# The last pair of heads on its way to the experts: two token tiles one behind the other

### What is the reference?

```python
x = x + tanh(g_xattn) * attention(layernorm(x), ctx, ctx, wq, bq, ..., wo, bo)      # 16 heads of 16
x = x + tanh(g_ffn)   * experts(layernorm(x), Wr, br, W1, b1, W2, b2)

# attention: softmax(q k^T / 4) v over up to 1601 context rows, then cv @ wo + bo
# experts:
gates = entmax_bisect(xt @ Wr + br)                       # 8 experts, alpha 1.5
h = relu(einsum('td,edf->etf', xt, W1) + b1[:, None, :])  # d 256, f 1024
y = einsum('etf,efd->etd', h, W2) + b2[:, None, :]
out = einsum('etd,te->td', y, gates)
```

### Which lines change?

`divide_last` no longer makes the high parts: ScalarE does, one half of 128 tokens after each two divisions. VectorE makes the low parts by halves. The two token tiles' sums lie in banks 2 and 3 in place of one bank, and each tile has a projection, statistics, an epsilon addition and a power on GpSimd of its own. Tile 0's turned rows go to bank 0 and are split by one instruction of each engine; tile 1's go to banks 1 and 7, and VectorE makes one of their two high parts. The pad matmuls are 2, 2, 13, 4 and 2 in place of 2, 4, 26 and 4, in bank 4 in place of 3.

```diff
--- before.py
+++ after.py
@@ -260,6 +260,11 @@
         def slot_needs(item):
             return pos_of[item] - 1
 
+        def last_rows_of_attn():
+            w = HG * DK
+            n = (NG - 1) % GK
+            return slice(w * n, w * n + w)
         def sums_and_values(item, w):
 
             sums, values = (1, 0) if item[0] == "last" else ((0, 1), (2, 0))[item[1]]
@@ -276,6 +281,16 @@
         def exps_before(gs):
 
             return HG * (gs - 1) if gs > (NG - 1) * STEPS else HG * gs - 1
+        HALVES = ST
+        def x2_rows(i):
+            return bank[2 + i][:, 0:D]
+        def turned(i, k):
+            return (bank[0][:, 128 * k:128 * k + 128], bank[(1, 7)[k]][:, 0:128])[i]
 
         def x_part(part):
 
@@ -317,7 +332,7 @@
         NH = E * FT
         LAG = 3
 
-        WARM_START, WARM_KEYS, WARM_COPY, WARM_TURN, WARM_NORM, WARM_SPLIT = 78, 12, 2, 4, 26, 4
+        WARM_START, WARM_KEYS, WARM_COPY, WARM_TURN, WARM_NORM, WARM_HALF, WARM_SPLIT = 78, 12, 2, 2, 13, 4, 2
         ROUTE_AT = 5
         GATE_STEPS = 22
         ROOT_STEP = 11
@@ -503,7 +518,10 @@
                 eng.wait_ge(S_("x_hi"), 1)
                 eng.tensor_tensor(x_part(xT_lo), xn[:, :, :].rearrange("p i d -> p (i d)"),
                                   x_part(xT_hi).bitcast(fp32), ALU.subtract).then_inc(S_("x_split"), 1)
-                inverse_deviation(1)
+                for i in range(ST):
+                    eng.wait_ge(S_("var2_made"), i + 1)
+                    eng.tensor_tensor(rstd[:, i:i + 1], vpe[:, i:i + 1], neg_half[:, i:i + 1], ALU.pow)\
+                       .then_inc(S_("rstd2_made"), 1)
                 eng.wait_ge(S_("gate_consts"), 3 + E)
                 eng.wait_ge(S_("gate_step"), ROOT_STEP)
                 eng.tensor_tensor(root[:, :, :], z2[:, :, :], half_c[:, :, :], ALU.pow).then_inc(S_("root_made"), 1)
@@ -603,11 +621,21 @@
                             piece += 1
                 copy_output(NG - 1)
 
-                for k in range(KT):
-                    eng.wait_ge(S_("y_turned"), k + 1)
-                    eng.activation(xT_hi[:, k, :], bank[k][:, 0:S], ACT.Copy).then_inc(S_("y_hi"), 1)
-                eng.activation(x_sb[:, :, :].rearrange("p i d -> p (i d)"), bank[2], ACT.Copy).then_inc(S_("x2_made"), 1)
+                rows = last_rows_of_attn()
+                for i in range(HALVES):
+                    eng.wait_ge(S_("o_divided"), KT + GP // HALVES * (i + 1))
+                    eng.activation(aT_hi[rows, KT - 1, 128 * i:128 * i + 128], divided[rows, 128 * i:128 * i + 128],
+                                   ACT.Identity, bias=bias_g[rows, KT - 1:KT]).then_inc(S_("last_hi"), 1)
+                eng.wait_ge(S_("y_turned"), 1)
+                eng.activation(xT_hi[:, :, 0:128], bank[0][:, 0:KT * 128].rearrange("p (k s) -> p k s", k=KT),
+                               ACT.Copy).then_inc(S_("y_hi"), 1)
+                eng.wait_ge(S_("y_turned"), 2)
+                eng.activation(xT_hi[:, 0, 128:256], turned(1, 0), ACT.Copy).then_inc(S_("y_hi"), 1)
+                eng.activation(x_sb[:, :, :],
+                               psum[:, 1024:2048].rearrange("p (i c) -> p i c", i=ST)[:, :, 0:D], ACT.Copy)\
+                   .then_inc(S_("x2_made"), 1)
 
                 def keep(e):
 
@@ -634,26 +662,35 @@
 
             @block.vector
             def _(eng):
-                def rows_of(n, i):
-                    return bank[2][:, D * i:D * i + D] if n else x_sb[:, i, :]
-                def row_stats(n):
+                def row_stats():
                     for i in range(ST):
-                        last = eng.bn_stats(stats[:, i, :], rows_of(n, i))
+                        last = eng.bn_stats(stats[:, i, :], x_sb[:, i, :])
                     last.then_inc(S_("bn_made"), 1)
-                    eng.wait_ge(S_("bn_made"), n + 1)
+                    eng.wait_ge(S_("bn_made"), 1)
                     for i in range(ST):
                         last = eng.bn_aggr(mv[:, i, :], stats[:, i, :])
                     last.then_inc(S_("stats_made"), 1)
-                    eng.wait_ge(S_("stats_made"), n + 1)
+                    eng.wait_ge(S_("stats_made"), 1)
                     eng.tensor_scalar(vpe[:, :], mv[:, :, 1], EPS, None, ALU.add).then_inc(S_("var_made"), 1)
 
-                def normalise(n):
-                    eng.wait_ge(S_("rstd_made"), n + 1)
+                def normalise():
+                    eng.wait_ge(S_("rstd_made"), 1)
                     for i in range(ST):
-                        eng.tensor_scalar(xn[:, i, :], rows_of(n, i), mv[:, i, 0:1], rstd[:, i:i + 1],
+                        eng.tensor_scalar(xn[:, i, :], x_sb[:, i, :], mv[:, i, 0:1], rstd[:, i:i + 1],
                                           ALU.subtract, ALU.mult).then_inc(S_("xn_made"), 1)
+                def second_stats(i):
+                    eng.wait_ge(S_("o_projected"), i + 1)
+                    eng.bn_stats(stats[:, i, :], x2_rows(i)).then_inc(S_("bn2_made"), 1)
+                    eng.wait_ge(S_("bn2_made"), i + 1)
+                    eng.bn_aggr(mv[:, i, :], stats[:, i, :]).then_inc(S_("stats2_made"), 1)
+                    eng.wait_ge(S_("stats2_made"), i + 1)
+                    eng.tensor_scalar(vpe[:, i:i + 1], mv[:, i, 1:2], EPS, None, ALU.add).then_inc(S_("var2_made"), 1)
+                def second_norm(i):
+                    eng.wait_ge(S_("rstd2_made"), i + 1)
+                    eng.tensor_scalar(xn[:, i, :], x2_rows(i), mv[:, i, 0:1], rstd[:, i:i + 1],
+                                      ALU.subtract, ALU.mult).then_inc(S_("xn_made"), 1)
 
                 def low_part(job):
                     src = ring_bank(job)
@@ -682,8 +719,8 @@
                     eng.tensor_copy(cT_hi[:, :, chunk(c)], raw_chunk(c)).then_inc(S_(f"c_hi{c}"), 1)
 
                 eng.wait_ge(S_("x_in"), 16)
-                row_stats(0)
-                normalise(0)
+                row_stats()
+                normalise()
                 ctx_lo(eng, 0)
                 eng.wait_ge(S_("wk_hi"), 1)
                 eng.tensor_tensor(w_lo["k"][:, :, :], w_raw["k"][:, :, :], w_hi["k"][:, :, :].bitcast(fp32),
@@ -773,7 +810,7 @@
                 def divide_last(g):
                     item = ("last", g)
                     w = HG * DK
-                    rows = slice(w * (g % GK), w * (g % GK) + w)
+                    rows = last_rows_of_attn()
                     eng.wait_ge(S_("sums_made"), KT + 1)
                     sums, values = sums_and_values(item, QUARTER)
                     eng.reciprocal(rec[:, 0:QUARTER], sums).then_inc(S_("rec_made"), 1)
@@ -785,10 +822,12 @@
                                                  values[of, :], tg[of, 0:1], rec[of, 0:QUARTER],
                                                  ALU.mult, ALU.mult)\
                            .then_inc(S_("o_divided"), 1)
-                    eng.wait_ge(S_("o_divided"), KT + GP)
-                    parts_of_attn(KT - 1, rows)
-                    eng.wait_ge(S_("attn_hi"), KT + 1)
-                    low_of_attn(KT - 1, rows)
+                    for i in range(HALVES):
+                        eng.wait_ge(S_("last_hi"), i + 1)
+                        of = slice(128 * i, 128 * i + 128)
+                        eng.scalar_tensor_tensor(aT_lo[rows, KT - 1, of], divided[rows, of], bias_g[rows, KT - 1:KT],
+                                                 aT_hi[rows, KT - 1, of].bitcast(fp32), ALU.add, ALU.subtract)\
+                           .then_inc(S_("last_lo"), 1)
 
                 def maximum_at(g, u):
                     maximum(*units(g, u, u + 1)[0][1:])
@@ -823,13 +862,21 @@
                     READ[kind](*more)
 
 
-                eng.wait_ge(S_("o_projected"), 1)
-                row_stats(1)
-                normalise(1)
-                for k in range(KT):
-                    eng.wait_ge(S_("y_hi"), k + 1)
-                    eng.tensor_tensor(xT_lo[:, k, :], bank[k][:, 0:S], xT_hi[:, k, :].bitcast(fp32), ALU.subtract)\
-                       .then_inc(S_("y_lo"), 1)
+                for i in range(ST):
+                    second_stats(i)
+                for i in range(ST):
+                    second_norm(i)
+                eng.wait_ge(S_("y_hi"), 1)
+                eng.tensor_tensor(xT_lo[:, :, 0:128], bank[0][:, 0:KT * 128].rearrange("p (k s) -> p k s", k=KT),
+                                  xT_hi[:, :, 0:128].bitcast(fp32), ALU.subtract).then_inc(S_("y_lo"), 1)
+                eng.wait_ge(S_("y_turned"), 3)
+                eng.tensor_copy(xT_hi[:, 1, 128:256], turned(1, 1)).then_inc(S_("y_hi_end"), 1)
+                eng.wait_ge(S_("y_hi"), 2)
+                eng.tensor_tensor(xT_lo[:, 0, 128:256], turned(1, 0), xT_hi[:, 0, 128:256].bitcast(fp32),
+                                  ALU.subtract).then_inc(S_("y_lo"), 1)
+                eng.wait_ge(S_("y_hi_end"), 1)
```

(56 more changed lines are left out.)

### What does the profiler show before the change?

One profiled execution on the slowest core, in us unless ns is written; L12 is line 12 of the kernel. 1 busy time (PEld: TensorE's weight loads), 2 busy tenths in 40 slices (PEclk: granted clock), 3 DMA queues, 4 the chain that ended last, 5 costly groups with the idle time before them and its releaser, 6 DMA issues.

```text
span 210.8 us, 4871 instructions; the slowest of 8 cores (210.4 to 210.8 us)
## 1 busy us (share of the span) xinstructions
PE 204.4 (97%) x1882; PEld 163.1 (77%) x1882; DVE 165.6 (79%) x329; ACT 149.2 (71%) x311; POOL 37.7 (18%) x57
## 2 busy tenths in 40 slices
PE   8999998999999999999999999999999999999993
PEld 8998876445554545544479999998999999999993
DVE  2596898889999899976854889887898788978552
ACT  2464425888889999898803978985888888888440
POOL 8127970000002350517001003100000000000000
PEclk9999999999999999999999999999999999999999
DMA  6973375739920006004100066655156655000001
GB/s 139 268 231 122 120 296 225 297 129 260 317 98 3 0 3 199 5 0 131 72 0 3 0 205 201 199 199 196 44 188 202 199 190 188 0 3 0 0 3 50
DMA packets 7079, 26.27 MB, mean 125 GB/s; under 512 B 1384, under 2 KB 3312, under 8 KB 5008
## 3 DMA queue, kind: packets, MB, share of 16 engines
q1 hardware_dynamic: 7056, 25.96, 37.8%
HBM read 19.98 MB, written 0.26 MB: 96 GB/s over the span
## 4 chain that ended last, share of the span: by engine, by line
PE 90%; ACT 5%; DVE 3%; issue 1%; DVEq 0%
PE psum L1274 22%; PE psum L1294 21%; PE psum L1197 13%; PE psum L1011 9%; PE psum L1073 7%; PE psum L1184 7%; PE psum L1004 5%; ACT prob L593 3%; DVE mx L721 1%; PE psum L1088 1%; ACT o_sb L583 1%; PE psum L1141 1%; PE psum L1103 1%; DVE divided L784 1%; PE psum L1324 1%
## 5 line engine op out<-in xcount | busy, mean ns | idle before, releaser
L721 DVE TENSOR_REDUCE mx<-psum 128x2 f32<-128x800 f32 (+2 forms) x64 | 61.5, 990 | 7.2 <-PE psum L1073 6.7
L593 ACT ACTIVATE prob<-psum 128x512 f32<-128x512 f32 (+1 forms) x112 | 57.3, 570 | 10.1 <-PE psum L1184 7.7
L838 DVE TENSOR_TENSOR w_lo<-w_raw,w_hi 128x512 fp32r<-128x512 f32 x56 | 38.5, 688 | 11.8 <-ACT w_hi L577 11.7
L577 ACT ACTIVATE w_hi<-w_raw 128x512 fp32r<-128x512 f32 x64 | 40.4, 631 | 0.0
L1294 PE MATMUL psum<-w_hi,h_hi 128*128 128x256 f32 x128 | 36.1, 282 | 0.0
L1294 PE MATMUL psum<-w_hi,h_lo 128*128 128x256 f32 x128 | 35.9, 281 | 0.0
L1294 PE MATMUL psum<-w_lo,h_hi 128*128 128x256 f32 x128 | 35.8, 280 | 0.0
L1197 PE MATMUL psum<-prob,v_sb 128*17 128x256 f32 (+1 forms) x416 | 35.1, 385 | 0.5
L1274 PE MATMUL psum<-xT_hi,w_hi 128*128 128x256 f32 x128 | 33.2, 281 | 0.0
L628 ACT ACTIVATE r_sb<-psum,cols_c 128x256 f32<-128x256 f32 x64 | 30.3, 473 | 4.2 <-PE psum L1274 3.0
L1274 PE MATMUL psum<-xT_hi,w_lo 128*128 128x256 f32 x128 | 32.9, 280 | 0.0
(11 more groups left out here) (166 smaller groups left out, 272.7 us busy)
## 6 DMA issues: line engine op xcount, KB each, us to landing
w_raw<-in_W SPq DMA_DIRECT2D x16, 1024.0 KB, 5.3
k_st<-kp_hi SPq DMA_DIRECT2D x14, 200.2 KB, 2.3
k_st<-kp_lo SPq DMA_DIRECT2D x7, 200.2 KB, 2.3
ctx_raw<-in_ctxT SPq DMA_DIRECT2D x2, 400.0 KB, 7.9
q_st<-qp_hi SPq DMA_DIRECT2D x4, 128.0 KB, 2.2
ctx_raw<-in_ctxT SPq DMA_DIRECT2D x1, 402.0 KB, 6.1
ctx_raw<-in_ctxT SPq DMA_DIRECT2D x1, 399.0 KB, 9.3
k_st<-kp_hi SPq DMA_DIRECT2D x6, 50.0 KB, 1.9
```

What stands on the lines that cost most here:

```text
L577: eng.activation(dst, raw, ACT.Copy).then_inc(S_("we_hi"), 1)
L593: eng.activation(prob[gs % PR][0:r, 0:len(tiles), h, :], score_bank(gs, h)[0:r, 0:S * len(tiles)] .rearrange("p (n s) -> p n s", s=S), ACT ...
L721: eng.tensor_reduce(mx2[:, g % 2, st, :, c], slot_of(item).rearrange("p (h t) -> p h t", h=HG)[:, :, 0:real_width(c)], AX.X, ALU.max).then ...
L838: eng.tensor_tensor(dst, raw, hi.bitcast(fp32), ALU.subtract).then_inc(S_("we_lo"), 1)
```

### What were the times without the change?

| what | value |
|---|---|
| time, median of 3 | 212.77 us (212.71 to 212.84) |
| span of the profiled execution, slowest core | 210.8 us |
| spans of the 8 cores | 210.4 to 210.8 us |
| mean granted TensorE clock of the cores | 0.998 to 1.000 |
| PE busy | 204.4 us (97%) |
| PEld busy | 163.1 us (77%) |
| DVE busy | 165.6 us (79%) |
| ACT busy | 149.2 us (71%) |
| POOL busy | 37.7 us (18%) |

### What happened to the run time?

The edit hardly moved the run time (-0.48%).

| | before | after |
|---|---|---|
| time, median of 5 executions each | 212.77 us (212.66 to 212.84) | 211.67 us (211.47 to 212.09) |
| ratio after / before | | 0.9952, interval 0.9941 to 0.9964 |
| span of the profiled execution | 210.8 us | 209.8 us |
| spans of the 8 cores | 210.4 to 210.8 us | 208.7 to 209.8 us |
| PE busy | 204.4 us | 202.4 us |

The change made the kernel 1.10 us faster, 0.5%. TensorE's busy time fell by 2.0 us, of which 13 pads of 0.12 us are 1.6 us.

The account below looks back on a forecast made before the run. A serial chain from the last attention matmul to the first expert matmul was taken as the bound; 1.1 us gained by the last normalised rows and the shorter turn behind them sum to 1.2 us, giving 211.55 us, range 211.15 to 212.2.

Parts of the forecast that it names:

- The bound: Between last attention matmul and first expert matmul: a serial chain binds the kernel; its saving reaches the end nearly whole.
- An earlier start of the statistics, by 0.7 us: After the divisions: ScalarE takes high parts meanwhile, low halves end at 109.2 and 109.55, tile 0's statistics start about 109.6.
- The statistics as the same work in smaller pieces: Per tile: bn_stats 0.38, aggregate 0.12, epsilon about 0.15, power 0.65 us, tile 0's hidden; last rows at 112.3 against 113.4.
- The turned rows: Behind the last normalise: 0.4 us to the transposes' end, 0.2 for ScalarE's copy, first expert matmul near 113.15.
- its sum of 1.2: Whole changed chain up to the first expert matmul: 1.2 us gained, of which 1.1 by the last normalised rows.
- The way to slower: Expert work behind fewer pads: TensorE's clock falls to half, 3 us take 6, about 214.6 us; slower 0.06.

### Why was the prediction right, and which of its sizes were off?

Predicted were 211.55 us, with a range of 211.15 to 212.2; measured were 211.67, where the kernel before took 212.77. Times inside the kernel are counted here from the start of the last reciprocal, the last instruction ahead of the changed part; "routing matmuls" are those right behind the experts' first twelve matmuls. The main cause of the gain is that the two token tiles form a pipeline over VectorE and GpSimd from the division to the normalisation, in place of one chain through which both pass together. With only the power on GpSimd made joint again, the statistics still started 2.67 us after the last reciprocal, but the last normalise ended at 6.07 us in place of 5.47, and the first expert matmul started at 7.16 in place of 6.31; before the change it started at 7.35. So 0.60 us of the gain hang on that one split directly; another 0.25 us are lost behind the normalisation, where four pads between the two tiles' transposes get in the way. With the statistics and the power both joint again the first expert matmul started at 7.28. The change also moved the two tiles' sums into two PSUM banks; no run put them back into one, so that part has no price of its own.

**The bound.** The prediction held that a serial chain between attention and experts sets the time there, and that behind it nothing gives the gain back. Right: the experts' first twelve matmuls were over 1.17 us earlier after the reciprocal, the mean span of the eight profiled cores fell by 1.15 us, and the time fell by 1.10 us. VectorE, ScalarE and GpSimd were busy for 165.8, 150.2 and 38.0 us where it was 165.6, 149.2 and 37.7: no work went away but pads, it was only put side by side.

**An earlier start of the statistics, by 0.7 us.** Measured 0.66 (2.67 against 3.33); forecast was a start at about 109.6 us, which is 2.59. The step said that VectorE ends the low parts of the two halves 2.19 and 2.54 us after the reciprocal, which counted ScalarE's high part of the second half as free. It is not: it took 0.40 us for 128 columns of 32 partitions, and VectorE waited 0.20 us for it, so the second low part ended at 2.64 us (the first at 2.09). The Trainium skill, "ScalarE: Activation LUTs", section "What ACT_TABLE_LOAD costs", states about 280 ns and 0.833 ns a column for an activation of 128 partitions with a bias operand of one value a partition; for 128 columns that makes an estimate of 0.39 us, and the trace agrees with 0.40. With both parts made by VectorE for all 256 tokens again, the statistics started 0.54 us later, and so did everything behind.

**The statistics as the same work in smaller pieces.** That tile 0's power on GpSimd hides behind VectorE's statistics of tile 1 was right; the sizes were off. A tile's bn_stats took 0.43 us alone, where two in one go took 0.76; its aggregate took 0.18 and not 0.12. From one tile's bn_stats to the next were 0.76 us, where the terms gave 0.65. The second variance came 4.25 us after the reciprocal and not 4.04. Part of that came back on GpSimd: one column's power took 0.56 us and not the 0.65 assumed. The last normalise ended 0.92 us earlier where 1.1 was forecast. This is the term that was mis-sized most.

**The turned rows.** Forecast were 0.4 us to the end of the transposes of the normalised rows and 0.2 for ScalarE's copy of 128 of their columns, with the low parts ready in time. The copy took 0.28 and the low parts were in time; from the last normalised row to the first expert matmul it took 0.84 us, where the forecast times give 0.85. The first expert matmul started 1.03 us earlier and not 1.2, but a wait of the expert matmuls for the second low part (0.14 us) went as well; the prediction said that the low parts would be in time and put no gain at it. So its sum of 1.2 was met by 1.17 through two misses against each other. With each copy and low part taking both tiles at once again, 0.11 us were lost at the first expert matmul, 0.25 after twelve.

**The way to slower.** The prediction gave little weight to a fall of TensorE's clock by fewer pads. It kept 1.00 through the changed part. The count was wrong, though: its fall from 36 to 21 pads compared unlike things, as 36 included two pads in front of this part, 21 did not. The like numbers are 34 and 21 (36 and 23 with them). The danger was real: without any of the 21 pads TensorE waited 1.70 us in one piece, its granted clock was 0.50 from about 112.4 to 119.2 us in the slowest core, and the kernel took 213.89 us, more than before the change and not far from the 214.6 that the prediction gave for this case. That price supposed 6 us at half the clock and 3 us of them lost; measured were about 6.8 us at half the clock and 2.2 us more than the changed kernel took. The kernel before with just the smaller pad counts waited 1.16 us in one piece and lost the clock in one core of eight in the profiled execution, and in seven of 28 spans of cores 4 to 7 over all its executions. The changed kernel halves its longest block of pads too, but its TensorE waits at most 0.16 us behind that block, and none of its 40 spans shows a lost clock (0.997 at least). That it kept the clock for the want of that wait fits these runs and is not shown by them: with the wait brought back by joint statistics, no span of 40 lost it. The Trainium skill, "TensorE: Matmul & The Clock Gate", section "What's actually happening", has two states, 2.4 and 1.2 GHz, for a busy and an idle TensorE; the levels of 1.00 and 0.50 here agree.

**The parts don't add up.** Taken back one at a time, the division by halves costs 0.53 us, the statistics by tile 0.96 and the turned rows 0.25, each at the start of the routing matmuls: 1.74 together, of a gain of 1.18 (means of cores 4 to 7; 1.17 in the profiled core). 0.24 of the 0.96 is a side effect, as the rows of that trace have it: the four pads between the two tiles' transposes stood in the way of rows that now came too close together. The rest, 0.32, goes with the pipeline, whose parts need each other. With the statistics joint, the division by halves brings their start forward by only 0.21 us (3.12 against 3.33); with the statistics by tile, taking the halves away costs 0.54. The difference is that rest: starting tile 0 early brings little if its statistics are made to wait for tile 1.

### What carries over to other kernels?

Where a serial chain runs over several engines and its work divides into independent tiles, send the tiles one behind the other, and split every link between them: one joint instruction in the middle, here a power of 0.71 us, gave back 0.85 of 1.04 us, 0.25 of it by pads that then stood in the way. Price a split by the instruction's fixed part as well as by its columns: half of a 0.71 us power took 0.56; a difference of rows between two traces tells where the time went but not what each part is worth, which only taking it back alone shows. Pads against the clock belong to the wait that they fill: recount them when a wait shortens, and don't leave them between pieces whose spacing has changed.

### What did the runs show of the hardware?

The clock does not answer every core alike. In the kernel before with fewer pads, a wait of TensorE of 1.16 us behind 13 pads was followed by the loss of the clock in one core of eight (0.50 from 115.3 to about 118.7 us), and the others kept 1.00 with the same instruction times; over its executions seven of 28 spans of cores 4 to 7 show a mean clock of 0.992 or less. The changed kernel with joint statistics had the same wait of 1.16 us behind as many pads and kept the clock in all eight cores of the profile and in all 40 spans of cores 4 to 7; with one power the wait was 1.05 us, and all eight kept it. What differs behind the wait is that these two have four pads between the tiles' transposes; no run tells whether these pads kept the clock. With all 21 pads gone and a wait of 1.70 us all eight lost it, but not at the same moment: in six about the time of the first transposes, in two only behind the last.

Small instructions have a large fixed part. VectorE's bn_stats of 256 columns from PSUM took 0.43 us alone and 0.76 for two. GpSimd's power of one column of 128 partitions took 0.56 us and of two columns 0.71; ScalarE's copy from PSUM took 0.28 us for 128 columns and 0.39 for 256. From these pairs the part that does not grow with the columns is, by estimate, 0.41 us of the power and 0.17 us of the copy.
